# Reordering GpSimd's scatters and subtractions, VectorE's mask merge and TensorE's boundary waits in a one-core graph transformer layer

## What was changed

Six small edits. GpSimd issues a scatter round behind the mix scaling instead of ahead of it. GpSimd does `mo_low(0, 2)` ahead of v's low part at head 4. VectorE's merge is cut in two: its first two instructions go ahead of piece 63's `t_low`, the third ahead of piece 64's `evict2`. TensorE waits for all 8 blocks of v's first layer only at the second half of `V2`'s chunks (the first half needs 4), and at `Q2` and `K2` for 7 blocks at the start and for the eighth at the eighth chunk. `proj_bank` is turned round, so that piece 64 goes to a bank that piece 63 doesn't hold.

```diff
--- before.py
+++ after.py
@@ -331,7 +331,7 @@
         sc_bank = bank[0:3]
         pt_bank = [bank[4], bank[5], bank[4]]
         av_bank = bank[6]
-        proj_bank = [bank[3], bank[7]]
+        proj_bank = [bank[7], bank[3]]
 
         starts = [k for k in range(LAYER_PIECES) if k - 1 not in WIDE]
 
@@ -585,14 +585,14 @@
 
                     pool.wait_ge(qf_hi, h + 1)
                     pool.tensor_tensor(qf_s[h % 2][:, 1, :, :], qf[h % 2], qf_s[h % 2][:, 0, :, :].bitcast(F32), ALU.subtract).then_inc(qf_lo, 1)
-                    if h % 2:
-                        put(h // 2)
                 if h % 2 == 1 and h >= 5:
 
                     c = (h - 5) // 2
                     pool.wait_ge(mix_done, 2 * c + 2)
                     pool.wait_ge(norm_inv, 2 * c + 2)
                     pool.tensor_tensor(moT[:, c, :], moT[:, c, :], norm[:, c % 2, :], ALU.mult).then_inc(mix_norm, 1)
+                if h < H and h % 2:
+                    put(h // 2)
                 if h == H:
 
                     pool.wait_ge(qf_lo, H)
@@ -629,13 +629,13 @@
                     c = (h - 4) // 2
                     pool.wait_ge(av_hi, c + 1)
                     pool.tensor_tensor(T_lo[:, c, :], norm[:, 1, :], T_hi[:, c, :].bitcast(F32), ALU.subtract).then_inc(av_done, 1)
+                if h == FIRST2:
+                    mo_low(0, 2)
                 if 1 <= h <= H:
 
                     g = h - 1
                     pool.wait_ge(v_hi, g + 1)
                     pool.tensor_tensor(v_s[:, :, 1, :], v_tok[:, :, g, 0:HD], v_s[:, :, 0, :].bitcast(F32), ALU.subtract).then_inc(v_lo, 1)
-                if h == FIRST2:
-                    mo_low(0, 2)
 
             pool.wait_ge(av_done, KT)
             pool.memset(v_flat[:, 0:3 * DM // 2], 0.0).then_inc(b_zero, 1)
@@ -986,13 +986,15 @@
 
         @block.tensor
         def _(pe):
-            def piece(k, dst, rhs_hi, rhs_lo, half=None):
+            def piece(k, dst, rhs_hi, rhs_lo, half=None, last_chunk=None):
 
                 if half != 1:
                     pe.wait_ge(lo_done, k + 1 + TURN)
                 w_hi = ring(whi, k).rearrange("p (c o) -> p c o", c=KT)
                 w_lo = ring(wlo, k).rearrange("p (c o) -> p c o", c=KT)
                 for c in range(KT) if half is None else range(4 * half, 4 * half + 4):
+                    if c == KT - 1 and last_chunk is not None:
+                        pe.wait_ge(evicted, last_chunk)
                     pe.matmul(dst, w_hi[:, c, :], rhs_hi[:, c, :], start=(c == 0), stop=False)
                     pe.matmul(dst, w_hi[:, c, :], rhs_lo[:, c, :], start=False, stop=False)
                     last = pe.matmul(dst, w_lo[:, c, :], rhs_hi[:, c, :], start=False, stop=(c == KT - 1))
@@ -1134,8 +1136,8 @@
                         n = KT + NT * o + t
                         if kh == 0:
                             take(pe, n)
-                        if k == V2 and t == 0:
-                            pe.wait_ge(evicted, KT)
+                        if k < V2 + 4 and t == 0:
+                            pe.wait_ge(evicted, KT if kh else KT // 2)
                         ins = wide(k, t, ring_bank(n), T_hi[:, 4 * kh:4 * kh + 4], T_lo[:, 4 * kh:4 * kh + 4], kh == 0, kh == 1)
                         if t < NT - 1 and kh == 1:
                             ins.then_inc(v2_full, 1)
@@ -1144,10 +1146,11 @@
                     n = k - T_V if k < V2 else k - V2 + 2 * NT
                     take(pe, n)
                     if k == Q2 or k == K2:
-                        pe.wait_ge(evicted, k - V2)
+                        pe.wait_ge(evicted, k - V2 - 1)
                     if k == K2:
                         pe.wait_ge(gp_dve, gp_by.count("dve"))
-                    piece(k, ring_bank(n)[:, 0:N], *((A_hi, A_lo) if k < V2 or T_Q <= k < Q2 or T_K <= k < K2 else (T_hi, T_lo)))
+                    piece(k, ring_bank(n)[:, 0:N], *((A_hi, A_lo) if k < V2 or T_Q <= k < Q2 or T_K <= k < K2 else (T_hi, T_lo)),
+                          last_chunk=k - V2 if k == Q2 or k == K2 else None)
 
             def mix_tile(i, half):
 
@@ -1490,16 +1493,18 @@
                 link(dve.tensor_tensor(ekeep, ekeep, ekey, ALU.mult))
                 dve.tensor_tensor(eidx, ekeep, edrop, ALU.add).then_inc(eidx_ready, 2)
 
-            def merge_masks():
-
+            def merge_masks(step):
+
+                if step == 1:
+                    dve.wait_ge(merged, 2)
+                    dve.tensor_tensor(mask8[:, :, :], mask8[:, :, :], init, ALU.add).then_inc(merged, 1)
+                    dve.wait_ge(merged, 3)
+                    return
                 for table in range(2):
                     dve.wait_ge(mask_in[table], 16)
                 dve.scalar_tensor_tensor(out=mask8[:, :, :], in0=found, scalar=NEG, in1=mask8[:, :, :],
                                          op0=ALU.is_equal, op1=ALU.mult).then_inc(merged, 1)
                 dve.scalar_tensor_tensor(out=init, in0=found, scalar=NEG / 2, in1=found, op0=ALU.is_gt, op1=ALU.mult).then_inc(merged, 1)
-                dve.wait_ge(merged, 2)
-                dve.tensor_tensor(mask8[:, :, :], mask8[:, :, :], init, ALU.add).then_inc(merged, 1)
-                dve.wait_ge(merged, 3)
 
             lo(4)
             repeats(0, 14)
@@ -1604,8 +1609,8 @@
                 for i in ahead(k):
                     lo(i)
                 n = k - T_V if k < V2 else k - V2 + 2 * NT
-                if k == K2 + 1:
-                    merge_masks()
+                if k in (K2 - 1, K2):
+                    merge_masks(k - K2 + 1)
                 if k < V2:
                     if k == T_V + 4:
                         dve.wait_ge(mix_full, H)
```

## The computation

```python
xn = layernorm(x)                                  # x: 384 tokens x 1024
# attention on a graph: two linear layers each for v, q and k
q = (xn @ wq.T + bq) @ wiq.T + biq                 # k and v likewise, 1024 x 1024 each
mask = full(-inf); mask[src, dst] = softplus(w)[type - 1]     # 6144 edges, the last writer stays
attn = softmax(q_h @ k_h.T / 8 + mask)             # 16 heads of 64
x = x + (attn @ v) @ wo.T + bo
# linear attention ("mix") beside it, on the same xn
qf, kf = elu(q @ Wf.T) + 1, elu(k @ Wf.T) + 1      # 256 features per head
x = x + (qf @ (kf.T @ v) / (qf @ kf.sum(0))) @ Wo.T
# mixture of experts: 8 experts of 1024 -> 2048 -> 1024, each token to its 2 best
x = x + sum_e cw_e * (relu(layernorm(x) @ W1_e + b1_e) @ W2_e + b2_e)
```

## Where the time went without the edit

| | |
|---|---|
| time, median of 3 runs | 1020.26 us (1018.85 to 1021.01) |
| profiled execution: its own time / its span | 1020.46 us / 1018.7 us |
| mean granted TensorE clock | 0.986 |
| busy in the span | PE 969.2, DVE 725.7, ACT 637.6, POOL 200.5 us |
| chain that ended last | PE 79%, DVE 6%, ACT 6%, DMA 4% |

### One profiled run, no edit

One profiled execution on the slowest core, in us unless ns is written; L12 is line 12 of the kernel. 1 busy time (PEld: TensorE's weight loads), 2 busy tenths in 40 slices (PEclk: granted clock), 3 DMA queues, 4 the chain that ended last, 5 costly groups with the idle time before them and its releaser, 6 DMA issues.

```text
span 1018.7 us, 14515 instructions
## 1 busy us (share of the span) xinstructions
PE 969.2 (95%) x5033; PEld 832.3 (82%) x5033; DVE 725.7 (71%) x934; ACT 637.6 (63%) x826; POOL 200.5 (20%) x179
## 2 busy tenths in 40 slices
PE   4998999989999998899999899999999999999898
PEld 3898999988999998787887778878787878788785
DVE  6787787752444456677735888888887878888687
ACT  4347777723332344879843677777777787878672
POOL 5002535343232212333310300000000000000013
PEclk9999999999999999999999899999999999999999
DMA  8731333246666685223223699999999999999986
GB/s 283 277 125 65 97 91 114 74 124 184 189 188 184 188 272 166 83 83 100 67 87 127 241 375 381 385 375 369 368 376 371 374 368 361 383 367 387 348 314 225
DMA packets 142791, 242.84 MB, mean 238 GB/s; under 512 B 8540, under 2 KB 49772, under 8 KB 140052
## 3 DMA queue, kind: packets, MB, share of 16 engines
q1 hardware_dynamic: 135780, 225.91, 64.9%
q0 software_dynamic: 4048, 11.92, 3.3%
q10 hardware_dynamic: 2912, 4.34, 1.1%
HBM read 210.89 MB, written 31.26 MB: 238 GB/s over the span
## 4 chain that ended last, share of the span: by engine, by line
PE 79%; DVE 6%; ACT 6%; DMA 4%; issue 2%; POOL 1%; SPq 1%; DVEq 0%; ACTq 0%; POOLq 0%
PE bank L1324 37%; PE bank L996 6%; PE bank L998 6%; PE bank L997 6%; PE bank L1010 4%; PE bank L1012 4%; PE bank L1011 4%; PE bank L1205 3%; PE bank L1077 2%; ACT dense L769 2%; PE bank L1219 2%; PE bank L1311 1%; PE bank L1231 1%; DVE wlo L1399 1%; DMA raw<-in_wffn 1%
## 5 line engine op out<-in xcount | busy, mean ns | idle before, releaser
L1667 DVE TENSOR_TENSOR wlo<-raw,whi 128x2048 fp32r<-128x2048 f32 x72 | 164.7, 2289 | 28.7 <-ACT whi L897 28.5
L897 ACT ACTIVATE whi<-raw 128x2048 fp32r<-128x2048 f32 x72 | 137.9, 1916 | 40.0 <-DMA raw<-in_wffn 21.7
L897 ACT ACTIVATE a_all<-raw 128x2048 fp32r<-128x2048 f32 x72 | 138.0, 1917 | 39.0 <-DMA raw<-in_wffn 21.7
L1399 DVE TENSOR_TENSOR wlo<-raw,whi 128x1024 fp32r<-128x1024 f32 (+1 forms) x72 | 106.1, 1478 | 65.5 <-ACT whi L680 65.1
L680 ACT ACTIVATE whi<-raw 128x1024 fp32r<-128x1024 f32 (+1 forms) x72 | 89.1, 1242 | 85.5 <-PE bank L1012 42.9
L996 PE MATMUL bank<-a_all,whi 128*128 128x384 f32 x320 | 108.7, 340 | 2.3 <-DVE t_all L1531 2.3
L1667 DVE TENSOR_TENSOR t_all<-raw,a_all 128x2048 fp32r<-128x2048 f32 x36 | 82.5, 2293 | 36.5 <-ACT a_all L897 36.3
L997 PE MATMUL bank<-a_all,whi 128*128 128x384 f32 x320 | 107.8, 337 | 0.0
L998 PE MATMUL bank<-a_all,wlo 128*128 128x384 f32 x320 | 107.7, 336 | 0.0
L1324 PE MATMUL bank<-a_all,xg 128*128 128x512 f32 x360 | 105.2, 406 | 1.2 <-DVE t_all L1667 1.2
L1324 PE MATMUL bank<-whi,t_all 128*128 128x512 f32 x288 | 100.4, 410 | 0.0
(11 more groups left out here) (277 smaller groups left out, 2014.2 us busy)
## 6 DMA issues: line engine op xcount, KB each, us to landing
raw<-in_wffn SPq DMA_DIRECT2D x144, 512.0 KB
raw<-in_wffn SPq DMA_DIRECT2D x72, 1024.0 KB
raw<-in_wall SPq DMA_DIRECT2D x28, 1024.0 KB
raw<-in_wall SPq DMA_DIRECT2D x32, 512.0 KB
yrows<-zero SPq DMA_DIRECT2D x24, 512.0 KB, 7.0
y_rows<-zero SPq DMA_DIRECT2D x8, 1024.0 KB, 8.8
dense<-yrows SPq DMA_DIRECT2D x8, 512.0 KB, 8.0
y_rows<-dense ACTq DMA_DIRECT2D x16, 256.0 KB, 5.8
```

The lines of the kernel that those rows point to most:

```text
L897: act.activation(hi_ring[u % RAW], raw[:, u % RAW, :], ACT.Copy).then_inc(hi_done, 2)
L1399: dve.tensor_tensor(ring(wlo, k), part(k), ring(whi, k).bitcast(F32), ALU.subtract).then_inc(lo_done, width(k))
L1667: dve.tensor_tensor(lo_ring[u % RAW], raw[:, u % RAW, :], hi_ring[u % RAW].bitcast(F32), ALU.subtract)\
```

## Forecast, written ahead of the run

TensorE was taken as the bound, with six idle gaps the edits could close. 3.94 + 4.06 + 4.44 + 4.1 + 0.5 = 17.0 us off 1020.46 gave 1003.5 us; range 1000.5 to 1009.5 at 0.86, own range 1001 to 1006.

## On the chip

Faster: a run takes 1.7% less time than it did.

The changed kernel takes 1004.23 us, the median of 4 runs (999.90 to 1004.48), against 1020.51 for the kernel before (4 runs, 1018.85 to 1021.01): a ratio of 0.9831, 95% interval 0.9806 to 0.9856. 1003.5 had been predicted. The profiled execution is the one of 999.90 us, with a span of 998.2 us and a mean granted clock of 0.995. The other three have spans of 1002.3 to 1002.8 us and clocks of 0.989 to 0.991, so its times must not be read against the median without care.

A forecast was written before the change was run, and what follows sets the result against it.

The forecast's parts named there:

- scaling ahead of the scatters: End of the mix loop: the 2.26 us stall at piece 28 goes with its slow clock, 3.94 us.
- boundary waits: Starts of V2, Q2 and K2: three stalls of 1.37, 1.37 and 1.32 us go, 4.06 us, without a clock term.
- merge: Piece 67: the 2.73 us stall and the slow clock behind it go, 4.44 us.
- `mo_low`: First mix tile: the 2.56 us stall and its clock, 4.1 us, limited by the third transposes of head 5.
- joins: Matmuls at the six closed gaps follow closer than the brackets count: up to 1.0 us, 0.5 taken.
- The stall goes, and with it the slow clock: Piece 28: with the scaling earlier, both the 2.26 us stall and 1.68 us of slow clock vanish, 3.94 us.
- The argument from two collisions: Merge: its slow 4.67 us instruction and GpSimd's subtraction waited for each other; the slow one is about 1.3 us of work.
- Tables: Rival, late tables stall K2's eighth chunk, 0.8 us in hand: 1005 to 1010 us, chance 0.12.
- Given back: Rival: transfers bound the experts, so half of the gain goes there: 1012 us, chance 0.06.
- slower: Rival: scatter rounds lengthen by much and TensorE stands waiting for the tables: 1031 us at 10 us per round, chance 0.04.
- nothing shows: Rival: each stall passes to another wait and the time stays at 1020 us, chance 0.03.
- The slow merge as its own work: Rival: the 4.67 us is work, so `t_low` ends 1.9 us late: 1005.4, or 1007 with slow clock, chance 0.05.

The follow-up runs named there:

- the merge with its boundary waits: Kernel before with only the split, earlier merge and the boundary waits edited: 1011.29 us, ratio 0.9905.
- pair 6 scaled ahead: Changed kernel with GpSimd's scaling of pair 6 right behind pair 5's, ahead of the last scatter round of the loop: 1005.52 us, again 1002.46 us.
- GpSimd cleared: Kernel before, merge left whole in place, GpSimd's 4.43 us mix subtraction moved from beside it into head 2: 1013.14 us, ratio 0.9924.
- the scatters alone: Kernel before with only the scatter rounds moved behind the mix scaling: 1017.57 us, ratio 0.9969.
- the boundary waits alone: Kernel before with only the waits at V2, Q2 and K2 for fewer blocks and the banks turned: 1015.50 us, ratio 0.9957.
- the merge alone: Kernel before with only the merge of the tables split and moved up by two pieces: 1017.72 us, ratio 0.9964.
- one round more: Changed kernel with one more scatter round behind the others, writing the last round's values again: 1006.54 us, ratio 0.9864.

## Review

### Why the prediction was right, and the step that missed

By the runs with one edit, and the merge with its boundary waits, the sum of the prediction reads as follows. Each term is taken over the stretch in which its edit acts: the scaling to the start of `V2`, the boundary waits to piece 67, the merge to head 4's product, `mo_low` from there to the transposes.

| term | predicted | measured |
|---|---|---|
| scaling ahead of the scatters | 3.94 | 2.85 |
| boundary waits | 4.06 | 4.83 |
| merge | 4.44 | 4.63 |
| `mo_low` | 4.1 | 3.95 |
| joins | 0.5 | in the terms |
| sum | 17.0 | 16.26 |

The measured terms add up to the 16.26 us that the stretch in the changed kernel shows, and the difference of the medians is 1020.51 - 1004.23 = 16.28. That these agree to the hundredth is luck, with executions that differ by microseconds. So is part of the forecast's nearness: the scaling fell 1.09 us short, and the boundary waits and the merge brought 0.77 and 0.19 more than their terms, of which the joins had foreseen 0.5. But the account closes, and in the profile no gain was given back: the experts take 398.36 us from the router's wait to the first wait behind them, against 398.63.

**The step that failed** is "The stall goes, and with it the slow clock". The second half held, the first did not: 0.97 us stayed. I had moved `mix_out` up by what it had waited and forgot what stands behind it. Before, GpSimd's scaling of pair 6 had ended when VectorE came to this low part:

```profile
211.13 1.00 POOL L595 TENSOR_TENSOR mo<-mo,norm 128x384 f32<-128x384 f32 x1
...
213.27 1.23 DVE L1399 TENSOR_TENSOR wlo<-raw,whi 128x1024 fp32r<-128x1024 f32 x1
```

With everything 2.5 us earlier on VectorE, and GpSimd's scatter round between its two scalings, the second scaling (208.50 to 209.51) falls on the low part, which ends 1.10 us behind it. With pair 6 scaled ahead the low part takes 1.25 us and the stretch is 1.26 us shorter, just what the term lacks: 2.85 + 1.26 = 4.11, with its join as predicted. I had used the same collision to cost the merge, in the paragraph below.

**Boundary waits.** No stall is left at the three, alone and together. What came with each stall beyond its length was 0.26 us, more than the 0.17 I gave for a join.

**Merge.** The argument from two collisions in the rows held: 1.35 us each, with the merge moved or with GpSimd cleared away. The Trainium skill (SBUF — State Buffer, "Who interferes with whom") has two inputs of VectorE in SBUF contend with GpSimd's reads, and the run with GpSimd cleared agrees, 4.67 against 1.35 us. The same section has the order of issue decide who waits; in the changed kernel the low part starts at 208.13 and the scaling at 208.50, and by that rule, taken by these starts, the low part would have won. In the rows it lost, in all five profiles with the scaling moved and pair 6 in its old place (2.48 to 2.49 us); the measurement decides. The same two forms meet once more in the changed kernel, and there the rule holds: the low part starts 0.23 us ahead and keeps its time, and the scaling takes 1.80 us instead of 1.00.

```profile
215.17 1.16 DVE L1402 TENSOR_TENSOR wlo<-raw,whi 128x1024 fp32r<-128x1024 f32 x1
...
215.40 1.80 POOL L593 TENSOR_TENSOR mo<-mo,norm 128x384 f32<-128x384 f32 x1 [5.89 <-DVE norm L1558]
```

**`mo_low`.** 3.95 to 3.99 us for 4.1, with the third transposes as the limit, at 0.81 us instead of about 1. VectorE's low part of 128x2048 (417.54 to 419.83) limits it at least as much as ScalarE's copy at 419.14, which I had named. v's low part behind `mo_low` took 0.68 us and not 0.4 (413.98 to 414.66), still 1.55 us ahead of the product that wants it at 416.21.

**Tables.** The prediction left 0.8 us in hand at the eighth chunk; it was 4.2 us at VectorE (tables at 346.96 + 8.2 = 355.2, wanted at 359.36) and 1.7 us more at the chunk. The 16 rounds started 1.3 us earlier relative to the mix's end, and not 2.4, since VectorE's chain was held by the low part: with pair 6 scaled ahead they start 2.5 us earlier, in both profiles. But each took 8.05 us and not 8.35, which is 4.8 us over 16. I had expected them longer if anything. In the profiles with the boundary waits they take 8.01 to 8.15 us on average, in those without 8.25 to 8.37; what sets their length was not tried.

**Given back, slower, nothing shows** did not happen. The slow merge as its own work is refuted by the run with GpSimd cleared.

The five scalings at earlier heads, costed at nothing, show nothing: from the first wait in the mix loop to its last matmuls it is 115.70 to 117.28 us in the six profiles with the scatters ahead, and 115.71 to 117.19 in the eight with the scaling ahead.

What stays open: why the low part lost to a scaling that began after it, and what sets the length of a scatter round.

### What to carry to other kernels

Price each stall as its own length, the clock behind it and the first instruction after it, and then check what the earlier work now runs beside: an engine that starts 2.5 us sooner meets other neighbours. Edits that look alike can need each other; the merge was worth 2.6 us alone and 4.6 with the wait for the last chunk. Where executions differ by more than an edit is worth, measure between two instructions on either side of it.

### What the runs showed that I had not expected

- The clock behind one and the same stall is not fixed. Behind 2.73 us at piece 67 it was 0.71 before, 0.73 with the scatters alone and 1.00 with the boundary waits alone. Behind 2.54 to 2.56 us at the first mix tile it was 0.63 before, 0.60 with the boundary waits alone, 0.65 with the scatters alone, 0.72 with the merge alone and 0.80 with GpSimd cleared. At the start of `K2`, 1.32 us left it at 1.00 and 1.78 us took it to 0.62.
- VectorE's low part began 0.02 us after a memset of GpSimd (208.11, 0.43 us) and ended 1.10 us after the scaling that followed the memset, as if GpSimd had kept it out from its memset on. Where it began ahead of the memset (212.85 and 213.80, with pair 6 ahead), it took 1.25 us; but there no scaling stood behind the memset, so the part of each is not shown.
- A load of 576 KB took 8.2 us in the changed kernel and 6.0 us with one round more, where it was issued 7 us later relative to the weights' loads. That this is the reason was not tried.
